# The expert tiles of a sandwich kernel: a loop over pairs of tiles, or 48 tiles written out and interleaved

### What does this kernel compute?

```python
H, I, E, K = 256, 176, 16, 2
def _swiglu(gu, inter):
    g, u = gu[..., :inter], gu[..., inter:]
    return silu(g) * u
topk_w, topk_idx = top_k(softmax(x @ gate_w.T), K)
combine = sum(one_hot(topk_idx, E) * topk_w[..., None], axis=1)
gu = einsum('th,ehj->etj', x, w_gate_up)
h = _swiglu(gu, I)
y = einsum('eti,eih,te->th', h, w_down, combine)
y = y + _swiglu(x @ shared_gate_up, 2 * I) @ shared_down
```

### What was edited?

The loop is gone: all 48 tiles are written out on every engine. On TensorE a step i holds the up-product of tile i, the transposes of h of tile i-1, the transposes of the rows of tile i+2, the load of the expert number of tile i+1, and the down-product of tile i-2. VectorE and ScalarE follow the same order. The gathered rows and the rows to be stored have four buffers in place of two.

```diff
@@ -1467,123 +1467,139 @@
         up, down_w = keep.expert_up, c.sb("down", [IH, NE, 2, HID])
 
         place = keep.acc[:].rearrange("p s k t -> p (s k t)")
-        widths = (HID, KT * P, INNER, INNER, 2 * P, HID)
-        starts = [2 * sum(widths[:n]) for n in range(len(widths))]
-        xs, xT, silu, h, hT, ys = ([place[:, start + b * width:start + (b + 1) * width] for b in range(2)] for start, width in zip(starts, widths))
+        used = [0]
+
+        def tiles(count, width):
+            start = used[0]
+            used[0] += count * width
+            return [place[:, start + b * width:start + (b + 1) * width] for b in range(count)]
+        X = 4
+        xs, xT, silu, h, hT, ys = tiles(X, HID), tiles(2, KT * P), tiles(2, INNER), tiles(2, INNER), tiles(2, 2 * P), tiles(X, HID)
         xT = [a.rearrange("p (k t) -> p k t", k=KT) for a in xT]
         hT = [a[0:IH, :].rearrange("p (i t) -> p i t", i=2) for a in hT]
         bank = c.banks(8)
         down_in = c.sem("down_in")
-        xs_in = [c.sem("xs_in0"), c.sem("xs_in1")]
-        stored = [c.sem("stored0"), c.sem("stored1")]
+        xs_in, stored = [c.sem(f"xs_in{b}") for b in range(X)], [c.sem(f"stored{b}") for b in range(X)]
         x_turned, xT_sb, gu_mm, silu_sb, h_sb, h_turned, hT_sb, y_mm, ys_sb = (
             c.sem(n) for n in ("x_turned", "xT", "gu_mm", "silu", "h", "h_turned", "hT", "y_mm", "ys"))
-        PASSES = SLOT_TILES // 2
-        row = lambda a, i: a[bass.ds(i * P, P), :]
-
-        def passes(eng, body):
-
-            body(0, True, False)
-            with eng.Fori(0, PASSES // 2 - 1) as n:
-                body(2 * n + 1, False, False)
-                body(2 * n + 2, False, False)
-            body(PASSES - 1, False, True)
+        N = SLOT_TILES
 
         with nc.Block() as block:
             @block.sync
             def _(sp):
-                def store(k, first, last):
-                    for b in range(2):
-                        sp.wait_ge(ys_sb, 2 * k + b + 1)
-                        sp.dma_start(row(sorted_y, 2 * k + b), ys[b][:]).then_inc(stored[b], DMA)
-
                 for e in range(NE):
                     sp.dma_start(down_w[:, e], w_down[e]).then_inc(down_in, DMA)
-                passes(sp, store)
-                for b in range(2):
-                    sp.wait_ge(stored[b], PASSES * DMA)
+                for i in range(N):
+                    sp.wait_ge(ys_sb, i + 1)
+                    sp.dma_start(sorted_y[i * P:(i + 1) * P, :], ys[i % X][:]).then_inc(stored[i % X], DMA)
+                for b in range(X):
+                    sp.wait_ge(stored[b], len(range(b, N, X)) * DMA)
 
             @block.gpsimd
             def _(pool):
-                for i in range(SLOT_TILES):
-                    if i >= 2:
-                        pool.wait_ge(x_turned, i - 1)
-                    pool.indirect_dma_start(out=xs[i % 2][:], out_offset=None, in_=tokens_x,
-                                            in_offset=bass.IndirectOffsetOnAxis(ap=keep.slot_token[:, i:i + 1], axis=0)).then_inc(xs_in[i % 2], DMA)
+                for i in range(N):
+                    if i >= X:
+                        pool.wait_ge(x_turned, i - X + 1)
+                    pool.indirect_dma_start(out=xs[i % X][:], out_offset=None, in_=tokens_x,
+                                            in_offset=bass.IndirectOffsetOnAxis(ap=keep.slot_token[:, i:i + 1], axis=0)).then_inc(xs_in[i % X], DMA)
 
             @block.tensor
             def _(pe):
-                def turn_x(k, b):
-                    pe.wait_ge(xs_in[b], (k + 1) * DMA)
+                def expert(i):
+                    return pe.value_load(keep.expert_of[0:1, i:i + 1], min_val=0, max_val=NE - 1)
+
+                def turn_x(i):
+                    b = i % 2
+                    pe.wait_ge(xs_in[i % X], (i // X + 1) * DMA)
+                    if i >= 2:
+                        pe.wait_ge(xT_sb, i - 1)
                     for f in range(KT):
-                        done = pe.transpose(bank[b][:, f * P:(f + 1) * P], xs[b][:, f * P:(f + 1) * P], keep.ident[:])
+                        done = pe.transpose(bank[b][:, f * P:(f + 1) * P], xs[i % X][:, f * P:(f + 1) * P], keep.ident[:])
                     done.then_inc(x_turned, 1)
 
-                def products(k, first, last):
-                    of = [pe.value_load(keep.expert_of[0:1, bass.ds(2 * k + b, 1)], min_val=0, max_val=NE - 1) for b in range(2)]
-                    for b, e in enumerate(of):
-
-                        pe.wait_ge(xT_sb, 2 * k + b + 1)
-                        for f in range(KT):
-                            done = pe.matmul(bank[2 + b][:, 0:2 * INNER], xT[b][:, f, :], up[:, bass.ds(e, 1), f, :].rearrange("p a f -> p (a f)"),
-                                             start=f == 0, stop=f == KT - 1)
-                        done.then_inc(gu_mm, 1)
-                    for b in range(2):
-                        if not last:
-                            turn_x(k + 1, b)
-                        pe.wait_ge(h_sb, 2 * k + b + 1)
-                        for i in range(2):
-                            done = pe.transpose(bank[4 + b][0:IH, i * P:(i + 1) * P], h[b][:, i * IH:(i + 1) * IH], keep.ident[:])
-                        done.then_inc(h_turned, 1)
-                    if first:
-                        pe.wait_ge(down_in, NE * DMA)
-                    for b, e in enumerate(of):
-                        if not first:
-                            pe.wait_ge(ys_sb, 2 * k + b - 1)
-                        pe.wait_ge(hT_sb, 2 * k + b + 1)
-                        for i in range(2):
-                            done = pe.matmul(bank[6 + b][:, 0:HID], hT[b][:, i, :], down_w[:, bass.ds(e, 1), i, :].rearrange("p a f -> p (a f)"),
-                                             start=i == 0, stop=i == 1)
-                        done.then_inc(y_mm, 1)
-
-                for b in range(2):
-                    turn_x(0, b)
+                def up_product(i, e):
+                    b = i % 2
+                    pe.wait_ge(xT_sb, i + 1)
+                    if i >= 2:
+                        pe.wait_ge(h_sb, i - 1)
+                    for f in range(KT):
+                        done = pe.matmul(bank[2 + b][:, 0:2 * INNER], xT[b][:, f, :], up[:, bass.ds(e, 1), f, :].rearrange("p a f -> p (a f)"),
+                                         start=f == 0, stop=f == KT - 1)
+                    done.then_inc(gu_mm, 1)
+
+                def turn_h(i):
+                    b = i % 2
+                    pe.wait_ge(h_sb, i + 1)
+                    if i >= 2:
+                        pe.wait_ge(hT_sb, i - 1)
+                    for n in range(2):
+                        done = pe.transpose(bank[4 + b][0:IH, n * P:(n + 1) * P], h[b][:, n * IH:(n + 1) * IH], keep.ident[:])
+                    done.then_inc(h_turned, 1)
+
+                def down_product(i, e):
+                    b = i % 2
+                    pe.wait_ge(hT_sb, i + 1)
+                    if i >= 2:
+                        pe.wait_ge(ys_sb, i - 1)
+                    for n in range(2):
+                        done = pe.matmul(bank[6 + b][:, 0:HID], hT[b][:, n, :], down_w[:, bass.ds(e, 1), n, :].rearrange("p a f -> p (a f)"),
+                                         start=n == 0, stop=n == 1)
+                    done.then_inc(y_mm, 1)
+
+                of = {0: expert(0)}
+                turn_x(0)
+                turn_x(1)
                 pe.wait_ge(keep.expert_up_in, NE * DMA)
-                passes(pe, products)
+                for i in range(N + 2):
+                    if i < N:
+                        up_product(i, of[i])
+                    if 1 <= i <= N:
+                        turn_h(i - 1)
+                    if i + 2 < N:
+                        turn_x(i + 2)
+                    if i + 1 < N:
+                        of[i + 1] = expert(i + 1)
+                    if i >= 2:
+                        if i == 2:
+                            pe.wait_ge(down_in, NE * DMA)
+                        down_product(i - 2, of.pop(i - 2))
 
             @block.scalar
             def _(act):
-                def copy_x(k):
-                    for b in range(2):
-                        act.wait_ge(x_turned, 2 * k + b + 1)
-                        act.activation(xT[b][:].rearrange("p k t -> p (k t)"), bank[b][:, 0:HID], ACT.Copy).then_inc(xT_sb, 1)
-
-                def body(k, first, last):
-                    for b in range(2):
-                        act.wait_ge(gu_mm, 2 * k + b + 1)
-                        if not first:
-                            act.wait_ge(h_sb, 2 * k + b - 1)
-                        act.activation(silu[b][:], bank[2 + b][:, 0:INNER], ACT.Silu).then_inc(silu_sb, 1)
-                    if not last:
-                        copy_x(k + 1)
+                def copy_x(i):
+                    act.wait_ge(x_turned, i + 1)
```

(42 more changed lines are left out.)

### What does the profiler show before the change?

The page is one execution under the profiler, slowest core; times in us unless marked ns, Lnnn a source line. Parts: engine busy times, 40 slices in busy tenths (PEclk is TensorE's granted clock), DMA queues, the critical chain, the costliest instruction groups (busy, mean ns, idle before and its releaser), DMA issues. The chain is left out here.

```text
span 1345.0 us, 19953 instructions
## 1 busy us (share of the span) xinstructions
PE 1176.3 (87%) x6960; PEld 1004.7 (75%) x6961; DVE 786.9 (59%) x1631; ACT 506.4 (38%) x941; POOL 269.3 (20%) x369
## 2 busy tenths in 40 slices
PE   6999999999999999999997676888864279789996
PEld 5888999898989888999996564555543278568786
DVE  5757475666666665747567592333344748665555
ACT  5674343434443434334354511111211335343322
POOL 1121010101111010101011002222263434123411
PEclk9999999999999999999998687999986568989998
DMA  3001000010000000100000704222331051100000
GB/s 134 9 0 40 1 32 8 0 39 0 31 8 0 31 8 0 39 0 0 1 1 9 259 1 133 82 82 79 78 108 47 0 165 33 32 0 1 16 17 32
DMA packets 30818, 52.32 MB, mean 39 GB/s; under 512 B 5712, under 2 KB 20016, under 8 KB 29488
## 3 DMA queue, kind: packets, MB, share of 16 engines
q1 hardware_dynamic: 26672, 40.91, 9.2%
q0 software_dynamic: 4096, 10.75, 3.0%
HBM read 36.70 MB, written 10.49 MB: 35 GB/s over the span
## 5 line engine op out<-in xcount | busy, mean ns | idle before, releaser
L619 POOL TENSOR_TENSOR linear_out_squares<-linear_out_squares,lin_sq 128x512 f32<-128x512 f32 x64 | 91.3, 1426 | 598.4 <-ACT lin_sq L520 595.5
L41 PE MATMUL lin_bank<-keep_xT_hi,lin_w_hi 128*128 128x512 f32 x384 | 155.4, 405 | 2.6 <-DVE keep_xT_lo L230 2.6
L42 PE MATMUL lin_bank<-keep_xT_lo,lin_w_hi 128*128 128x512 f32 x384 | 152.6, 397 | 0.0
L43 PE MATMUL lin_bank<-keep_xT_hi,lin_w_lo 128*128 128x512 f32 x384 | 152.3, 397 | 0.0
L575 DVE TENSOR_TENSOR lin_st<-lin_bank,lin_mask 128x512 f32<-128x512 f32 x64 | 44.3, 692 | 174.7 <-PE lin_bank L430 174.7
L516 ACT ACTIVATE lin_o<-lin_bank 128x512 f32<-128x512 f32 x64 | 38.3, 599 | 189.9 <-PE lin_bank L461 189.9
L457 PE MATMUL lin_bank<-lin_st,lin_v 128*128 128x128 f32 x512 | 94.0, 275 | 0.0
L461 PE MATMUL lin_bank<-lin_qd,lin_state 128*128 128x128 f32 x448 | 87.2, 276 | 0.0
L41 PEld LDWEIGHTS lin_bank<-keep_xT_hi,lin_w_hi 128*128 128x128 f32 x384 | 72.8, 190 | 17.9 <-issue 3.0
L43 PEld LDWEIGHTS lin_bank<-keep_xT_hi,lin_w_lo 128*128 128x128 f32 x384 | 72.6, 189 | 17.8
L42 PEld LDWEIGHTS lin_bank<-keep_xT_lo,lin_w_hi 128*128 128x128 f32 x384 | 72.7, 189 | 14.7
(11 more groups left out here) (365 smaller groups left out, 2881.5 us busy)
## 6 DMA issues: line engine op xcount, KB each, us to landing
lin_raw<-in_wp SPq DMA_DIRECT2D x8, 1024.0 KB, 4.8
sorted_y<-linear_out_acc SPq DMA_DIRECT2D x48, 128.0 KB, 1.8
experts_up_expert_up<-in_wgu SPq DMA_DIRECT2D x16, 352.0 KB, 7.6
experts_down<-in_wdn SPq DMA_DIRECT2D x16, 176.0 KB
keep_x<-in_x SPq DMA_DIRECT2D x4, 512.0 KB, 7.5
lin_raw_out<-in_wop SPq DMA_DIRECT2D x8, 256.0 KB, 2.5
tokens_x<-linear_out_acc SPq DMA_DIRECT2D x4, 512.0 KB, 9.0
linear_out_acc<-in_ffn_up SPq DMA_DIRECT2D x2, 1024.0 KB, 6.5
```

Source lines behind the costliest of these rows:

```text
L41: nc.tensor.matmul(out, lh, rh, start=first, stop=False, skip_group_check=skip)
L42: nc.tensor.matmul(out, lh, rl, start=False, stop=False, skip_group_check=skip)
L43: return nc.tensor.matmul(out, ll, rh, start=False, stop=last, skip_group_check=skip)
L619: pool.tensor_tensor(part, part, sq[:, a, :], ALU.add).then_inc(squares_sb, 1)
```

### What were the times without the change?

| what | value |
|---|---|
| time, median of 3 runs | 1329.32 us (1327.37 to 1330.63) |
| span of the profiled execution | 1345.0 us |
| PE, DVE, ACT, POOL busy, whole span | 87%, 59%, 38%, 20% |
| first up-product of the experts to the end of the stage's last copy | about 821.6 to 979.5 us |
| PE, PEld, DVE, ACT, POOL busy in 821.6 to 979.5 | 137.91, 90.53, 54.64, 30.57, 41.81 us of 157.90 |
| granted clock of PE in 821.6 to 979.5 | 0.99 |
| DMA share in 821.6 to 979.5 | 0.27, 81 GB/s |

### Did it help?

Run time went down by 2.9%.

The changed kernel takes 1288.74 us (median of 4 runs, 1286.28 to 1290.36); the kernel before, beside it, 1328.52 us. The ratio is 0.9708, 95% interval [0.9685, 0.9731]: 39.8 us less, where 16 to 17 us had been forecast.

The account below looks back on a forecast made before the run. TensorE was taken to bound the experts' stage: 2.58 us of need plus 0.35 us for loads and addresses gives 2.93 us a tile, 0.36 less, 17 us over 48 tiles. Forecast 1312 us, range 1300 to 1325.

Parts of the forecast that it names:

- TensorE sets the pace, and all that is saved is on the path: Experts' stage, 821.6 to 979.0 us: TensorE paces it at 3.29 us a tile; the next stage waits for the last store.
- The waits for ScalarE and VectorE inside a pass and the loop's step go, 0.36 us a tile: TensorE in the experts' stage: operands made one step earlier end these waits; a tile takes 0.36 us less, 17 us over 48.
- 0.35 us a tile stay for the expert-number loads and the addresses: TensorE, each tile: one load behind short transposes and the setting up of addresses remain, allowed 0.35 us.
- the pause ahead of each pass, 0.38 or 0.74 us: TensorE before the next pass: two expert-number loads each time, the loop's step in every second one; 0.38 and 0.74 us in turn.
- TensorE needs 2.58 us a tile without gaps: TensorE, each tile: up-records 1.24 us, down-records 0.92, four transposes 0.42, sum 2.58; 0.71 us of a tile is gaps.
- Gathers and stores keep up: Row gathers, 0.95 us each, and stores in the experts' stage: with four buffers they keep up.
- The opposite outcome, a tile of 3.72 us with the full pause at every load: TensorE: 0.74 us pause each tile, another 0.4 before each down-product; 3.72 us a tile, kernel about 1350 us; slower given 0.07.

### Why was the prediction wrong: the gaps went altogether?

The main cause of the 39.8 us: before the change TensorE stood idle for about a quarter of every tile, and afterwards not at all in the steady steps. In the middle of the stage a tile went from 3.26 to 2.49 us, 0.77 us less, 37 us over 48 tiles. The two ends of the stage give some 2 us of it back, as the first down-product comes 7.5 us after the first up-product in place of 5.6; so the profiled stage is 35.2 us shorter. The direction, the engine that sets the pace and the path to the end were forecast rightly; of the size, less than half.

- **TensorE sets the pace, and all that is saved is on the path: right.** The stage went from 157.9 to 122.7 us. The stage behind it had 80.2 us before (in the second of two profiles) and 81.5 us after.
- **The waits for ScalarE and VectorE inside a pass and the loop's step go, 0.36 us a tile: right in kind, too small in the loop.** With the loop and the loads' pause already gone, the new order with two buffers still took 14.7 us off (1308.35 to 1293.63 us), 0.31 us a tile, where 0.27 us was left for these waits in the forecast. Two places of the timeline give it: the second h turned 0.28 us late and the down-products begun 0.3 us late, in every pass of two tiles. For the loop's step the forecast had 0.09 us a tile, 4 us; with the loop alone written out the kernel took 11.4 us less.
- **0.35 us a tile stay for the expert-number loads and the addresses: the step that failed.** Nothing stayed. In the steady steps of the changed kernel every product starts where the one before it ends, and with the load put directly ahead of the product that uses it, the kernel took 1287.98 us, the same. The forecast had taken the pause ahead of each pass, 0.38 or 0.74 us, as the price of two loads and the loop's step, and left 0.35 us for loads and addresses in every tile. 0.35 us is 17 us over 48 tiles, most of the 23 us that the forecast missed.
- **What that pause was.** With the loop alone written out, the kernel took 1317.12 us, 11.4 us less; with the loads also moved behind the up-products, 1308.35 us, 8.8 us less again, and the pause was gone. With the same two loads behind the wait for h it rose to 1333.89 us. These times fit one reading: TensorE takes its instructions up in order, so a load behind a wait for data just being made starts only when that wait is over, and all that follows stands behind it. No row of the trace shows a load itself, so the reading is argued from the times. In the pairs the second of the two down-products waited for a copy that ended 0.3 us after the first had started, and the loads came behind that. In the interleaved order, by this reading, each operand was made a step earlier, no wait holds TensorE, and the load passes while earlier matmuls run.
- **TensorE needs 2.58 us a tile without gaps: 0.09 us too much, 4 us in all.** Start distances taken over eight records had a seam between the two products in them. Without it four up-records take 1.19 us (1.24 forecast) and four down-records 0.87 (0.92).
- **Gathers and stores keep up: right with four buffers,** and there the four matter: with two the changed kernel took 1293.63 us, 4.9 us more, some 3 of them ahead of the first down-product.
- **The opposite outcome, a tile of 3.72 us with the full pause at every load, did not come.** The nearest to it was the order of pairs without the loop, with the loads put behind the wait for h: that kernel was slower than the one before by 0.45%.

So of the 39.8 us the written-out loop gave 11.4, the loads out of the wait's shadow 8.8, the interleaved order 14.7 and the third and fourth buffers 4.9, taken in this order and by the medians. The profiled stages, one execution each, give 9.3, 5.5, 15.5 and 5.0 us, 35.3 in all, so a part is known to some 2 or 3 us. The interleaved order with the loop kept was not tried, nor how the loop's 11.4 us divide between its branch and the addresses worked out from its counter.

The busy share had hidden this. PE was shown busy in 137.9 of 157.9 us, which would leave 20 us to gain, and the stage lost 35. The Trainium skill says in "Perfetto Trace Analysis", section "Identifying the Most-Contended Engine", that matmul busy time is a poor measure of the distance from the limit because pipelined matmuls look smaller in the trace, and that the useful work done against the peak and the busy share of weight loads are better ones. The trace agrees that the matmuls' share misled, by those 20 and 35 us. Weight loads were busy in 90.5 of 157.9 us, 57%, and are now in 91.25 of 122.7, 74%: here 74% is what they reach when the steady steps have no gap.

### What carries over to other kernels?

Work out an engine's need by start-to-start distances inside one product, not by its busy share. Here every gap above that need went from the steady steps, the one booked to the register loads included. Price a register load by the wait ahead of it: put it behind a long stretch of queued matmuls and not behind a wait for data just made. The same two loads made the kernel take 1308.35 us behind queued up-products and 1333.89 us directly behind the wait for h. With the steps of neighbouring tiles interleaved so that each operand is a step old, the load came free in both places that were tried (1288.74 and 1287.98 us).

### What did the runs show of the hardware?

Two loads of an expert number and one address set-up took at most 1.8 us of TensorE's instruction stream, if they start when the wait ahead of them is over: with the loop written out, the copy that the second down-product waits for ended at 887.98 us, and the next up-product began at 889.76. With the loads put behind the wait for h, the down-products began 1.54 us behind the transposes of h. The Trainium skill gives in "DMA: Bandwidth & Descriptors", section "Latency and other measured facts", a floor of about 600 ns for a `tensor_load`. If the loads here are of that kind, two make 1.2 us by estimate, which the 1.54 us, with the address in it, does not contradict.

By their place alone the same two loads made a pass of two tiles 5.69, 6.09 or 6.66 us long: ahead of the transposes, behind the down-products, and behind the wait for h. A loop of 11 rounds, two passes each, cost the kernel 11.4 us, about 1 us a round (0.87 by the lengths of the passes), though its visible step was 0.36 us.
